# v projected and stored first, later statistics, and zero rows scattered to free slots, in a gated-linear-attention and mixture-of-experts block

**Profiler page.** The page is one execution under the profiler, slowest core; times in us unless marked ns, Lnnn a source line. Parts: engine busy times, 40 slices in busy tenths (PEclk is TensorE's granted clock), DMA queues, the critical chain, the costliest instruction groups (busy, mean ns, idle before and its releaser), DMA issues.

```text
span 572.9 us, 8861 instructions
## 1 busy us (share of the span) xinstructions
PE 429.3 (75%) x2170; PEld 254.9 (44%) x2171; DVE 345.0 (60%) x613; ACT 230.9 (40%) x521; POOL 304.7 (53%) x230
## 2 busy tenths in 40 slices
PE   2479970313568798699889989999999999999400
PEld 1134320101223354255465557767767767677200
DVE  4665867999989979985755633333333333333065
ACT  0526642300133132122554525556655656566221
POOL 4052695146768468576720006656566656666535
PEclk9989996655759899899999999999999999999855
DMA  8334998745535234232988845666666666664493
GB/s 265 110 111 160 304 330 279 270 150 171 186 123 185 89 126 151 106 114 65 357 288 238 176 149 85 112 101 114 103 112 112 112 102 110 111 85 57 55 318 121
DMA packets 78616, 90.42 MB, mean 158 GB/s; under 512 B 7704, under 2 KB 66808, under 8 KB 78584
## 3 DMA queue, kind: packets, MB, share of 16 engines
q1 hardware_dynamic: 47584, 54.82, 31.6%
q0 software_dynamic: 14592, 19.47, 20.0%
q10 hardware_dynamic: 16408, 15.73, 8.5%
HBM read 50.66 MB, written 39.34 MB: 157 GB/s over the span
## 4 chain that ended last, share of the span: by engine, by line
PE 54%; DVE 19%; issue 9%; DMA 8%; POOL 4%; ACT 2%; ACTq 2%; SPq 0%; POOLq 0%; DVEq 0%
PE mm_ps L315 33%; PE sum_ps L315 12%; DVE st L959 4%; PE turn_ps L1276 3%; DVE kv L951 3%; PE mm_ps L1374 3%; POOL qs L529 2%; DMA rows_scratch<-zrow 2%; DMA eb<-n_L_ffn_expert_bias_dram 2%; PE sum_ps L1247 2%; DVE w_gu L1181 2%; DMA vrep<-v_scratch 1%; DMA y_scratch<-y,X 1%; ACTq L636 1%; DVE ghead L1111 1%
## 5 line engine op out<-in xcount | busy, mean ns | idle before, releaser
L586 POOL DMA_INDIRECT y_scratch<-y,X x80 | 124.3, 1554 | 126.7 <-ACT y L815 96.6
L315 PE MATMUL mm_ps<-w_gu,xT 128*128 x480 | 103.9, 352 | 1.6 <-DVEq L1159 1.5
L529 POOL TENSOR_TENSOR qs<-st,q_sb 128x1024 f32<-128x1024 f32 x32 | 75.4, 2356 | 49.0 <-DVE st L959 24.3
L1071 DVE TENSOR_TENSOR xT<-turn_ps,xT 128x256 f16<-128x256 f32 x80 | 33.9, 425 | 88.0 <-ACT xT L726 88.0
L315 PE MATMUL sum_ps<-wd,hT 112*128 x320 | 82.4, 380 | 0.0
L558 POOL DMA_INDIRECT rows_scratch<-rows,slot_u x64 | 64.0, 1001 | 27.2 <-issue 15.1
L959 DVE TENSOR_TENSOR_SCAN st<-sum_ps,kv 128x512 f32<-128x512 f32 x64 | 75.1, 1210 | 1.0
L315 PE MATMUL mm_ps<-an2T,w 128*128 128x512 f16 x264 | 65.1, 403 | 13.6 <-DVE h_mlp L1080 11.1
L1247 PE MATMUL sum_ps<-qs,sumk 128*32 128x512 f32 x128 | 38.2, 710 | 38.5 <-POOL qs L529 37.2
L315 PEld LDWEIGHTS mm_ps<-w_gu,xT 128*128 128x128 f16 x480 | 46.6, 97 | 33.0 <-issue 2.7
L1164 DVE SCALAR_TENSOR_TENSOR h<-mm_ps,X,sl 128x224 f32<-128x224 f32 x80 | 36.1, 451 | 40.9 <-ACT sl L799 40.9
(11 more groups left out here) (165 smaller groups left out, 533.4 us busy)
## 6 DMA issues: line engine op xcount, KB each, us to landing
vrep<-v_scratch SPq DMA_DIRECT2D x64, 256.0 KB
rows_scratch<-zrow ACTq DMA_DIRECT2D x16, 685.0 KB, 11.7
X<-rows_scratch SPq DMA_DIRECT2D x80, 137.0 KB, 2.6
w_gu<-y_scratch SPq DMA_DIRECT2D x16, 256.0 KB, 6.1
y_scratch<-zrow ACTq DMA_DIRECT2D x6, 640.0 KB, 5.9
w_gu<-in_L_ffn_gate_proj_dram SPq DMA_DIRECT2D x16, 224.0 KB, 6.8
w_gu<-in_L_ffn_up_proj_dram SPq DMA_DIRECT2D x16, 224.0 KB, 7.1
wd<-in_L_ffn_down_proj_dram SPq DMA_DIRECT2D x1, 3136.0 KB, 17.4
```

The source lines that it names most:

```text
L315: last = nc.tensor.matmul(out_ap, lhsT, rhs, start=(n == 0), stop=(n == len(pairs) - 1))
L529: nc.gpsimd.tensor_tensor(qs[:, u % 2, :, :], st[:, u % 2, :, :], pair_bc(q_sb[:, TOK(a)]), ALU.mult).then_inc(s["qs_ready"], 1)
L586: nc.gpsimd.indirect_dma_start(y_dram[u % 2], bass.IndirectOffsetOnAxis(ap=X[:, u, TOKEN_C:TOKEN_C + 1].bitcast(U32), axis=0), y[:, u, :], ...
L1071: nc.vector.tensor_tensor(xT[:, u % 2, 1, :, :].rearrange("p c n -> p (c n)"), PS[u % 2][:, 0:KC * P], xT[:, u % 2, 0, :, :].rearrange("p ...
```

**Old kernel.**

| What | us |
|---|---|
| median of 3 runs (lowest, highest) | 575.49 (574.5, 575.81) |
| the profiled execution | 574.92 |
| its span | 572.9 |
| TensorE busy / VectorE / GpSimd / ScalarE | 429.3 / 345.0 / 304.7 / 230.9 |
| from the start of the span to the first product of the recurrence | 40.67 |
| routing on VectorE, first and last start | 81.55 to 121.45 |
| overlapped iterations, until the tile loop | 122 to 336 |
| first and second gate/up product of the tile loop start | 336.36, 337.95 |
| loads of X start; load of 14 experts' wd issued | 300.4; 307.9 |

**Computes.**

```python
x0 = layernorm(x)                                  # feeds attention and experts
xn = rmsnorm(x0, ln1)
q, k, v, g = xn@Wq, xn@Wk*scaling, xn@Wv, xn@Wg+bg
gk = log_sigmoid(xn@Wkg1@Wkg2 + bkg2) / 16
for t in range(512):                               # 16 heads, state 8 x 16
    S = S*exp(gk[t])[:, None] + k[t][:, None]*v[t][None, :];  o[t] = q[t]@S
a = x0 + (silu(g) * headnorm(o)) @ Wo
s = a + (silu(rmsnorm(a, ln2)@W1) * (rmsnorm(a, ln2)@W3)) @ W2
top_w, top_idx = top_k(softmax(x0@router.T + expert_bias), 4)   # top_w / sum(top_w)
m = sum_j top_w[j] * expert[top_idx[j]](x0)        # gate, up, silu, down
out = x + s * silu(m)
```

**Modification.** v becomes outputs 0 and 1 of a batch; the weights are split per column group in the order of use, each with its own wait; on ScalarE q and k are split first, then the decay weights and v, and the router and g behind the high part of batch 0. Of the small loads ln1 goes first on ScalarE's queue, the others behind weights and x on SyncE's. The statistics of batches 2 and 3 go behind steps 0 and 1 of the recurrence. The 16 bulk zero stores go; VectorE computes the numbers of the 2,048 free slots (four small operations in the routing, five behind route_ready) and GpSimd scatters zero rows there (NPAD is 16), and the token scatters start at step 2.

```diff
+    PADS = SLOTS - T * TOP
+    NPAD = PADS // P
-        Z_OUT, K_OUT, V0_OUT, V1_OUT, LG_OUT, Q_OUT, G0_OUT, G1_OUT = range(8)
+        V0_OUT, V1_OUT, Z_OUT, K_OUT, LG_OUT, Q_OUT, G0_OUT, G1_OUT = range(8)
+        LOW_PARTS = {V0_OUT: 2 * KC, V1_OUT: 2 * KC, Z_OUT: 3 * KC, K_OUT: 3 * KC, LG_OUT: 3 * KC + 1, Q_OUT: 4 * KC + 1,
+                     G0_OUT: 5 * KC + 1, G1_OUT: 5 * KC + 1}
-        STEP_ENDS = [7, 11, 14, 17, 20, 24, 24, 24]
+        STEP_ENDS = [5, 9, 13, 17, 21, 24, 24, 24]
+        SCATTER_FROM = 2
...
 # SyncE
             load_x(0)
-            for w, col in ((Wv, VC), (Wg, GC)):
-                sp.dma_start(wa_raw[:, :, col:col + D], ...).then_inc(s["wa_in"], 16)
+            sp.dma_start(wa_raw[:, :, VC:VC + D], ...).then_inc(s["wv_in"], 16)
             for w, col in ((Wq, QC), (Wk, KCOL)):
-                sp.dma_start(...).then_inc(s["wa_in"], 16)
-            for c in range(1, B):
+                sp.dma_start(...).then_inc(s["wqk_in"], 16)
+            sp.dma_start(wa_raw[:, :, GC:GC + D], ...).then_inc(s["wg_in"], 16)
+            load_x(1)
...
-                if u == 0:
-                    for c in range(2):
-                        sp.wait_ge(vt_out[c], 16 * (b + 2))
+                if u % 4 == 0:
+                    sp.wait_ge(vt_out[u // 4], 16 * (b + 2))
...
-            sp.wait_ge(s["scatter"], 16 * NT * TOP)
+            sp.wait_ge(s["scatter"], 16 * (NT * TOP + NPAD))
             for u in range(UN):
                 load_rows(0, u)
             load_down(0, E - 2)
 # GpSimd
-            for t in range(TPB, NT):
+            for t in range(TPB, 2 * TPB):
                 normed_rows(t)
...
                 product(0, u)
-                if 1 <= u <= 3 * KC:
-                    mlp_weights((u - 1) // 3, (u - 1) % 3)
+                if u == 0:
+                    pool.wait_ge(s["ln_ready"], 3)
+                if u < 2:
+                    for t in range((u + 2) * TPB, (u + 3) * TPB):
+                        normed_rows(t)
+                else:
+                    mlp_weights((u - 2) // 3, (u - 2) % 3)
...
+            def scatter_pads(n):
+                for _, i in zip(range(n), pads):
+                    nc.gpsimd.indirect_dma_start(
+                        rows_dram, bass.IndirectOffsetOnAxis(ap=pad_u[:, i:i + 1], axis=0),
+                        zrow[:, :], None).then_inc(s["scatter"], 16)
...
-                if b == 0 and u == 0:
+                if b == 0 and u == SCATTER_FROM:
                     pool.wait_ge(s["route_ready"], 1)
-                    pool.wait_ge(s["zero_fill"], 16 * NT)
-                if b is not None:
+                if b == 1 and u == 0:
+                    pool.wait_ge(s["pads_ready"], 1)
+                if b is not None and (b > 0 or u >= SCATTER_FROM):
                     scatter(2)
+                if b == B - 1 and u < U // 2:
+                    scatter(2)
+                    scatter_pads(-(-NPAD // (U // 2)))
 # ScalarE
...
-                    zero(rows_dram[t * (SLOTS // NT):(t + 1) * (SLOTS // NT)], "zero_fill")
 # VectorE
+            qk_low(1); dh_low(VC, 2 * KC)
             low_rows(0)
+            decay_low(); router_low(); qk_low(0)
...
+            take_out(0, V0_OUT); dh_low(GC, 3 * KC + 1); take_out(0, V1_OUT); row_scales(0, TPB); take_out(0, LG_OUT)
...
-            for c in range(1, B):
-                statistics(c)
-            for i in range(OUTS):
-                take_out(0, i)
-            scales(TPB, NT, TPB + NT)
+            statistics(1)
+            scales(TPB, 2 * TPB, 3 * TPB)
             low_rows(1)
...
             for u in range(FIRST):
                 for _ in recurrence(0, u):
                     pass
+                if u == 0:
+                    row_scales(TPB, 2 * TPB)
+                    statistics(2)
+                    statistics(3)
+                if u == 1:
+                    scales(2 * TPB, NT, 6 * TPB)
+                    row_scales(2 * TPB, NT)
                 for p, i in outs_at(u):
                     if turned_before(p, i):
                         low_rows(turned_before(p, i))
                     take_out(p, i)
...
             nc.vector.tensor_copy(slot_u[:, :, :], slot_f[:, :, :]).then_inc(s["route_ready"], 1)
+            step(nc.vector.tensor_tensor(past, of_e(pads_to[:, :]), ..., ALU.is_le))
+            step(nc.vector.tensor_tensor(past, past, of_e(held[:, :]), ALU.mult))
+            step(nc.vector.tensor_reduce(pad_f, past, AX.X, ALU.add))
+            step(nc.vector.tensor_tensor(pad_f, pad_f, pad_no[:, :], ALU.add))
+            nc.vector.tensor_copy(pad_u[:, :], pad_f).then_inc(s["pads_ready"], 1)
 # TensorE
             def project(p, i):
+                if p == 0:
+                    pe.wait_ge(s["wprep_dve"], LOW_PARTS[i])
...
             turn_rows(0)
-            pe.wait_ge(s["wprep_dve"], NWPREP)
```

More of the change, by code:

```diff
@@ L60, in build_block @@
     SLOTS = SLOT_TILES * P
+    PADS = SLOTS - T * TOP
+    NPAD = PADS // P
+    assert PADS % P == 0
     ROW = D + 2 + E
@@ L94, in build_block @@
         xn = sb("xn", [P, NT, D], F32)
+        zrow = sb("zrow", [P, ROW], F32)
         ident = sb("ident", [P, P], F32)
@@ L107, in build_block @@
         one_e = sb("one_e", [P, E], F32)
+        pad_no = sb("pad_no", [P, NPAD], F32)
+        pad_u = sb("pad_u", [P, NPAD], U32)
         steps128 = sb("steps128", [P, E, NT], F32)
@@ L138, in build_block @@
         qs = sb("qs", [P, 2, 2, L], F32, att)
-        zrow_f = sb("zrow", [P, 2 * P + 32], F32, att)
-        zrow = zrow_f[:, 0:ROW]
-        sb("fill1", [P, KC * 2 * I - 2 * P - 32], F32, att)
+        sb("fill1", [P, KC * 2 * I], F32, att)
         g_sb = sb("g_sb", [P, KC, T], F32, att)
@@ L185, in build_block @@
         slot_f = rsb("slot_f", (P, TOP, NT))
+        held, pads_to, past, pad_f = mx, need, eqc[:, 0:NPAD, :], sm[:, 0:NPAD]
         rt.close()
@@ L243, in build_block @@
         s = {n: sem(n) for n in """
-            const_pool const_dve x_in0 x_in1 x_in2 x_in3 wa_in wz_in small_in stats ln_chain ln_ready
+            const_pool const_dve x_in0 x_in1 x_in2 x_in3 wqk_in wv_in wg_in wz_in ln1_in bz_in bg_in late_in stats ln_chain ln_ready
             an_ready anhi_ready anlo_ready xn_ready wk1_t wk1_copied wz_ready rw_t wprep_act wprep_dve w13_in
-            wo_in w2_in zero_fill tp_ready proj_ready evac_act evac_dve z_ready zs_ready
-            a_ready dve_chain pool_chain act_chain exp_ready m16_ready cum_ready route_ready ex_in
+            wo_in w2_in tp_ready proj_ready evac_act evac_dve z_ready zs_ready
+            a_ready dve_chain pool_chain act_chain exp_ready m16_ready cum_ready route_ready pads_ready ex_in
             scatter zero_row bz_neg wv_mean wv_ready dve_max vt_ready vt_out0 vt_out1 prep_done vr_in0 vr_in1
@@ L277, in build_block, with qk_view, qk_raw, dh_view @@
         xq = [s[f"x_in{c}"] for c in range(B)]
[L278 to L282, removed]
+        WK1p = M[0][0:R, 0:KC * P].rearrange("p (c n) -> p c n", c=KC)
+        RWp = O0[:, 0:KC * E].rearrange("p (c n) -> p c n", c=KC)
+        Zp = M[3][:, 0:KC * QK].rearrange("p (c n) -> p c n", c=KC)
         def hk_view(ap, from_hk):
             return ap.rearrange("p (h k) -> p k h", k=KD) if from_hk else ap.rearrange("p (k h) -> p k h", k=KD)
[L288 to L293, removed]
-        Z_OUT, K_OUT, V0_OUT, V1_OUT, LG_OUT, Q_OUT, G0_OUT, G1_OUT = range(8)
+        def qk_view(ap):
+            return ap.rearrange("p (w k h) -> p w k h", w=2, k=KD)
+        def qk_raw(c):
+            return wa_raw[:, c, QC:QC + 2 * QK].rearrange("p (w h k) -> p w k h", w=2, k=KD)
+        def dh_view(c, part, col):
+            return w_a[:, part, c, col:col + D].rearrange("p (d h) -> p d h", d=HD)
+        def dh_raw(c, col):
+            return wa_raw[:, c, col:col + D].rearrange("p (h d) -> p d h", d=HD)
+        V0_OUT, V1_OUT, Z_OUT, K_OUT, LG_OUT, Q_OUT, G0_OUT, G1_OUT = range(8)
+        LOW_PARTS = {V0_OUT: 2 * KC, V1_OUT: 2 * KC, Z_OUT: 3 * KC, K_OUT: 3 * KC, LG_OUT: 3 * KC + 1, Q_OUT: 4 * KC + 1,
+                     G0_OUT: 5 * KC + 1, G1_OUT: 5 * KC + 1}
         OUTS = 8
@@ L381, in _, with strided @@
             load_x(0)
-            for w, col in ((Wv, VC), (Wg, GC)):
-                sp.dma_start(wa_raw[:, :, col:col + D], w.rearrange("(c p) n -> p c n", p=P)).then_inc(s["wa_in"], 16)
+            sp.dma_start(wa_raw[:, :, VC:VC + D], Wv.rearrange("(c p) n -> p c n", p=P)).then_inc(s["wv_in"], 16)
             for w, col in ((Wq, QC), (Wk, KCOL)):
-                sp.dma_start(wa_raw[:, :, col:col + QK], w.rearrange("(c p) n -> p c n", p=P)).then_inc(s["wa_in"], 16)
-            for c in range(1, B):
+                sp.dma_start(wa_raw[:, :, col:col + QK], w.rearrange("(c p) n -> p c n", p=P)).then_inc(s["wqk_in"], 16)
+            sp.dma_start(wa_raw[:, :, GC:GC + D], Wg.rearrange("(c p) n -> p c n", p=P)).then_inc(s["wg_in"], 16)
+            load_x(1)
+            def strided(w, offset, ap):
```

(113 more changed lines are left out.)

**Estimate beforehand.** The prediction took the weight split at the start, the coupled steps with the routing, and the hand-over to the expert tiles to bound the kernel in turn; -7 + 7 - 1.5 + 5 = +3.5 gave 579 us, 570 to 586 in 8 of 10 cases.

**Effect.** Run time went up by 2.3%.

The changed kernel takes 588.72 us (587.52 to 589.85, 4 runs) against 575.65 us before: ratio 1.023, 95% interval 1.0203 to 1.0258, so 13 us slower. The profiled execution took 587.52 us, its span is 585.4.

What follows compares the result with a forecast made beforehand.

Steps and rivals of the forecast that it cites:

- the hand-over to the expert tiles: After the last recurrence product: 38 scatters instead of 18, wd lands near 343, TensorE wants it at 337.7, about 5 us waiting.
- The start: Weight split up to the recurrence: first projection near 16 us, recurrence near 34 instead of 40.67, 7 us sooner.
- Step 1 of the recurrence: Coupled steps before the routing: late scales of batches 2 and 3 make TensorE stand about 6.5 us, +7 by routing start.
- The routing: Wins 4.15 us as ScalarE fills the k bank in time, pays about 2.7 for nine free-slot operations: nearly -1.5.
- the prediction's 318: At the hand-over: 38 scatters take 48 us, so X cannot be loaded before about 318 us.
- the forecast sum of 3.5: Whole kernel, in us: -7 + 7 - 1.5 + 5 = +3.5, so 579 us.

**Why the prediction had the side right and the size wrong.**

The prediction gave 579 us (570 to 586) for a change that takes 588.72, against 575.65 before: slower, as forecast, but by 13 us where 3.5 were forecast. The main cause is the hand-over to the expert tiles. There the down weights (wd) are loaded behind the last scatter and behind 16 loads of slot rows; the change left 38 scatters (22 of token rows, 16 of zero rows for the free slots) behind the last recurrence product where 18 were, the load of wd went out at 328.74 us instead of 307.95, and TensorE stood 10.1 us at the first tile until it had landed. With wd loaded ahead of the zero rows, all scatters kept and X as late as in the changed kernel, the ratio to the kernel before fell from 1.023 to 1.0067; with the bulk zero stores put back and no zero rows scattered it fell to 1.0015 (0.9997 to 1.0032).

Point by point:

- *The start is 7 us shorter.* Right: the recurrence starts at 33.56 us instead of 40.67. With its own waits the first weight split starts at 7.33 us instead of 16.46.
- *Step 1 of the recurrence gives 7 us back, since the scales of batches 2 and 3 come behind its second step.* Right: TensorE stands 6.66 us before the transposes of batch 2, and routing starts at 81.80 us, 0.25 later than before. With the statistics of these batches put back ahead of the recurrence this wait is gone and routing starts at 77.28.
- *The routing wins 4.15 us, since a multiply no longer waits for ScalarE to fill the k bank, and pays 2.7 for nine operations on the free slots: -1.5 in all.* Wrong in its sum. The wait for the k bank is gone, but the multiply behind the routing starts at 127.14 us against 126.81 before. From the start of the routing's first operation to that of the last one the stretch takes 40.12 us where it took 39.90. Operations on VectorE that ran beside a long one on GpSimd (a product by q, or the preparation of the MLP weights, which the change put one step later) took longer: the one that adds the selection masks took 1.93 us, 0.40 before, and its end came 0.28 us behind GpSimd's operation of 3.03 us. VectorE's row, then GpSimd's (timeline after; start, length, line, operation):

```profile
100.27 1.93 DVE L1078 TENSOR_TENSOR Msel<-gt,eq 128x256 f32<-128x256 f32 x1
```

```profile
98.89 3.03 POOL L566 TENSOR_TENSOR w<-w_raw,w 128x1408 f16<-128x1408 f32 x1
```

  Three more grew so (2.20 us for 1.33, 1.43 for 0.42, 2.28 for 0.69) and one shrank (0.80 for 2.27): 3.5 us in all, and about 0.8 for the four operations inside the routing. That took up the k bank's 4.15. The five operations behind the routing cost nothing on balance, since the last one that names the tiles took 0.19 us instead of 1.86. The Trainium skill, page "SBUF — State Buffer", section "SBUF: two separate sides", has it that VectorE and GpSimd share one pair of ports, as "an **exclusive lock**, not a bandwidth split", also for VectorE operations with two inputs in SBUF beside a GpSimd operation that reads SBUF. The trace agrees: 1.93 us instead of 0.40 beside GpSimd. That this is the cause was read from the times and not tried by a run.
- *The hand-over costs 5 us.* The mechanism was right, the term mis-sized: TensorE waits 10.1 us. Three things were short. Loads of the slot rows (X) started at 321.24, not 318: the first of the 38 scatters came 1.9 us later than before, and they took 51.2 us and not 48 (38 at 1.27 us; at the 1.3 us that the prediction names it would be 49.4), three of them 1.8 us or more instead of 0.96. The 3.5 us that the prediction's 318 leaves between the last scatter and X come from no row; they were 1.7. TensorE waits for both loads of wd, and the small one for the last two experts, which took 7.4 us when it was issued 13.6 us behind the large one, now follows 0.5 us behind it and lands at 348.96, 3.7 us behind it. And the wait left TensorE at a granted clock of 0.58: from the transposes behind the wait to those of the next tile but one it takes 6.57 us, 5.14 before, 1.4 us more. The Trainium skill, page "DMA: Bandwidth & Descriptors", section "Queues, rings and completion order", states that on each DMA engine the descriptors of a ring are consumed in order. The trace agrees: 448 KB took 19.7 us behind 3136 KB, 7.4 otherwise. The scatters did have some room: in the kernel before, SyncE's queue waited for the last scatter and then 5.0 us more for TensorE's last transposes, so the loads of X at 300.45 were set by these. Before's waits (SyncE from 285 to 360 us; waited for, us in total, times, longest):

```profile
SPq L452 <- PE turn_ps L1344: 5.0, 1, 5.0
SPq L455 <- DMA rows_scratch<-rows,slot_u: 1.8, 1, 1.8
```

- *Nothing changes in the overlapped iterations between routing and tile loop.* The prediction has no term for them; they cost 1.65 us: at 127.14 the changed kernel is 0.33 us late, at the first tile product (338.34 against 336.36) 1.98. Some 1.3 of it appear right behind two groups of twelve MLP products that took TensorE longer. The first took 5.10 us instead of 4.34, with a granted clock of 0.55 instead of 0.77 from 190 to 195 us, and VectorE then waits 0.88 us for TensorE before the gating at 196.51, 0.20 before; the second took 4.44 instead of 2.75, with a clock of 0.82 instead of 1.00 from 222 to 231. TensorE had stood idle for 5.67 us ahead of the first (4.73 before), and equally long ahead of the second in both kernels. TensorE's timeline, before and then after:

```profile
189.11 4.34 PE L315 MATMUL mm_ps<-an2T,w 128*128 128x512 f16 x12 [4.73 <-DVE h_mlp L1080]
220.33 2.75 PE L315 MATMUL mm_ps<-an2T,w 128*128 128x512 f16 x12 [1.67 <-issue]
```

```profile
189.74 5.10 PE L329 MATMUL mm_ps<-an2T,w 128*128 128x512 f16 x12 [5.67 <-DVE h_mlp L1167]
221.70 4.44 PE L329 MATMUL mm_ps<-an2T,w 128*128 128x512 f16 x12 [1.66 <-issue]
```

  From 127.14 to the first tile product the changed kernel takes 211.2 us, the kernel before 209.55 for the same stretch. With wd loaded early the two groups took 5.01 and 4.43 us and the stretch 211.1; with the zero stores back 4.15 and 2.75, and 209.4; with the early statistics back and the zero rows still scattered 4.29 and 2.75, and 210.1. So the place of wd doesn't bring it, nor do the zero rows by themselves; why the clock is lower there stays open.

Added up by the traces: -7.1 at the start, +7.35 in the steps, +0.1 in the routing, +1.65 in the iterations, +10.2 of waiting, +1.4 for the slow tile, -1.1 from there to the end, most of it behind the last tile: 12.5, which is the difference of the spans (585.4 and 572.9). Against the forecast sum of 3.5 the hand-over is the largest miss (5.2 us more of waiting and the 1.4 of the slow tile), then the iterations (1.65) and the routing (1.6). The 4 us that stay with wd loaded early (ratio 1.0067) are more than the 0.9 us by which its profiled span is longer than the first one of the kernel before; these two were not taken side by side, the profiled run was the fastest of its six, and where the rest lies isn't known.

**What to carry to other kernels.**

Before work is moved from bulk stores to an engine's queue, look for what that queue releases last: twenty more scatters of 1.27 us cost nothing on GpSimd, which was idle there, and 10 us on TensorE, since a load that had nothing to do with them (wd) waited behind them in a third engine's queue. A load belongs ahead of every wait that it doesn't need. And work that is postponed out of the start comes due where an engine that runs its queue in order first needs it: 7 us won there were lost again in one wait of 6.66 us.

**What the runs showed of the hardware.**

An indirect scatter of 128 rows takes GpSimd 0.96 us and 0.30 us to the next, 1.27 us a piece; three of 38 in the changed kernel and one of 18 in the kernel before took 1.8 to 1.9 us, while nothing else ran on GpSimd. Two VectorE operations with two inputs that took about 0.4 us in the kernel before took 1.43 and 1.93 us where they began beside a GpSimd operation, and each ended 0.28 us behind it. A wait of 10 us cost TensorE 1.4 us more behind it, at a granted clock of 0.58 for about 6 us. The second of two loads in one queue took 19.7 us instead of 7.4 with the larger one just ahead of it.
